# A graph layer with a two-expert FFN: 24 raw rows instead of 36, the table before the edge checks, a 19th gathered tile, and a reordered list schedule

## What was changed

One tile more is gathered (308 chunks instead of 292) and one less is dense; the gathered units are now one single tile and nine pairs, the dense ones three pairs. Two batches instead of three are gathered from x. VectorE makes the table in one go after a first pass over the dense tiles' edges; the other edge checks come behind it, are in part merged, and of the counts for the dense tiles only the first is made ahead of the table. The edge loads are cut and reordered. The schedule gets other start times and durations. The branch on the flag has its two arms swapped (the flag's test is turned round), which is left out below.

```diff
-G_TILES = 18
+G_TILES = 19
...
-RAW_BATCHES = 3
+RAW_BATCHES = 2
...
 
-GATHERED = [Unit("G", i, 2 * i, 2, PAIR) for i in range(8)]
-GATHERED += [Unit("G", 8 + i, 16 + i, 1, P) for i in range(2)]
-DENSE = [Unit("D", 0, 18, 2, PAIR), Unit("D", 1, 20, 2, PAIR), Unit("D", 2, 22, 1, P),
-         Unit("D", 3, 23, 2, P + TAIL)]
+GATHERED = [Unit("G", 0, 0, 1, P)] + [Unit("G", i, 2 * i - 1, 2, PAIR) for i in range(1, 10)]
+DENSE = [Unit("D", 0, 19, 2, PAIR), Unit("D", 1, 21, 2, PAIR), Unit("D", 2, 23, 2, P + TAIL)]
 WINDOWS = [-(-u.tok // WIN) for u in DENSE]
...
+CHECK0 = G_NODES // STEP - 5
+N_CHECK = N_CHUNKS - CHECK0
 assert N_EDGES == N_NODES * P // STEP and max(WINDOWS) < THRESH
...
     done, units = {}, []
-    now, clock, gather = 42.0, 2.0, {}
+    now, clock, gather = 34.0, 3.4, {}
     batches = [(b,) for b in range(N_BATCHES)]
     for b, i in [(b, i) for b in range(N_BATCHES) for i in range(QUADS)]:
-        if (b, i) == (RAW_BATCHES, 0):
-            clock = 48.0
         clock += 1.25 * len(quad(b, i))
-        gather[b] = clock + 3.0 if b >= RAW_BATCHES else 40.0
+        gather[b] = clock + 3.0 if b >= RAW_BATCHES else 37.0 + 5.0 * b
     pieces = []
...
-            t = 24.0 + 0.65 * (REC0[v] + g // 4 * BLOCK + BLOCK)
+            t = 24.0 + 0.75 * (REC0[v] + g // 4 * BLOCK + BLOCK)
...
-            return 1.45 if name == "batch" else 0.95
+            return 1.65 if name == "batch" else 1.13
...
-        return {"mult": 0.86 * half, "merge": 0.5 * len(batches_of(u)), "lin": 1.72 * half,
-                "turn": 0.44 * half, "l1a": 2.2 * half, "l1b": 1.75 * half, "l1c": 1.75 * half,
-                "l2": 1.9 * half, "tgt": 0.25, "spr": 0.86 * half, "l3": 3.2 * half}[name]
+        return {"mult": 0.86 * half, "merge": 0.48 * len(batches_of(u)), "lin": 1.86 * half,
+                "turn": 0.65 * half, "l1a": 2.75 * half, "l1b": 1.9 * half, "l1c": 1.9 * half,
+                "l2": 2.1 * half, "tgt": 0.35, "spr": 1.0 * half, "l3": 3.8 * half}[name]
...
-        ACT_TILES = (3, 3, 3, 2, 2, 2, 1)
-        ACT_ROWS = 10
+        ACT_TILES = (3, 3, 3, 3, 3, 3, 1)
+        ACT_ROWS = 8
...
             sp.dma_start(src_first[:, :], src[:, 0:RAW_BATCHES * BATCH]).then_inc(s_first_src, 16)
+            sp.dma_start(dst_i[:, CHECK0:N_CHUNKS - 1], dst[:, CHECK0:N_CHUNKS - 1]).then_inc(s_dense_edges, 16)
             for g, (t0, n) in enumerate(groups):
                 if n == 4:
                     sp.dma_start(x_sb[:, t0:t0 + n, :],
                                  x[t0 * P:(t0 + n) * P, :].rearrange("(t p) d -> p t d", p=P)
                                  ).then_inc(s_x[g], 16)
-                    if g == 0:
-                        sp.dma_start(dst_i[:, 0:N_CHUNKS - 1], dst).then_inc(s_edges, 16)
-                    if g == 1:
-                        sp.dma_start(w_all[:, 0:N_CHUNKS - 1], wgt).then_inc(s_edges, 16)
-                        sp.dma_start(nxt_i[:, 0:N_CHUNKS - 1], nxt).then_inc(s_nxt, 16)
+                    if g == 3:
+                        sp.dma_start(dst_i[:, 0:CHECK0], dst[:, 0:CHECK0]).then_inc(s_edges, 16)
                 else:
...
+            sp.dma_start(nxt_i[:, 0:N_CHECK - 1], nxt[:, CHECK0:N_CHUNKS - 1]).then_inc(s_nxt, 16)
             sp.dma_start(src_all[:, 0:N_CHUNKS - 1], src).then_inc(s_src, 16)
+            sp.dma_start(w_all[:, 0:N_CHUNKS - 1], wgt).then_inc(s_wgt, 16)
...
-                if i in (3, 5, 7, 8, 9):
+                if i in (4, 7, 8, 9):
...
             with pool.If(pool.value_load(flag[0:1, 0:1], min_val=0, max_val=1)):
+                for b in range(RAW_BATCHES, N_BATCHES):
+                    for i in range(QUADS):
+                        slot = b % RING * QUADS + i
+                        if b >= RING:
+                            pool.wait_ge(s_used[slot], b // RING)
+                        for pos, j in quad(b, i):
+                            c = b * BATCH + j
+                            pool.indirect_dma_start(
+                                rows[:, b % RING * BATCH + pos, :], None, table[:, :],
+                                bass.IndirectOffsetOnAxis(ap=src_all[:, c:c + 1], axis=0)
+                            ).then_inc(s_rows[slot], 16)
...
-            for v in range(len(DENSE)):
+            def count(v):
                 pe.wait_ge(s_smaller_n, v + 1)
                 pe.matmul(u.hid_ps[v % 2][:, v * THRESH:(v + 1) * THRESH], ones[:, :],
                           smaller_n[:, v, :], start=True, stop=True).then_inc(s_counted, 1)
+
+            pe.wait_ge(s_pad, 2)
+            count(0)
+            pe.wait_ge(s_edge, 1)
+            pe.matmul(u.tok_ps[:, 0:BASES], top_row[:, :],
+                      dst_f[:, 0:BASES * TRIPLE:TRIPLE], start=True, stop=True)
+            for g in range(4):
+                last = pe.matmul(u.mid_ps[SLOT * g:SLOT * (g + 1), 0:N_BATCHES], top_row[:, 0:SLOT],
+                                 dst_f[:, TRIPLE * g:BASES * TRIPLE:BATCH], start=True, stop=True)
+            last.then_inc(s_base, 1)
             pe.wait_ge(s_const, 7)
             pe.wait_ge(s_fault, 1)
             pe.transpose(u.mid_ps[0:1, 0:P], fault[:, :], ident[:, :]).then_inc(s_fault_t, 1)
+            for v in range(1, len(DENSE)):
+                count(v)
             pe.wait_ge(s_flag, 1)
 
             def select_batch(b):
...
+            def dense_edge_floats():
+                dve.wait_ge(s_dense_edges, 16 * 2)
+                dve.tensor_copy(dst_f[:, CHECK0:N_CHUNKS],
+                                dst_i[:, CHECK0:N_CHUNKS]).then_inc(s_dense_edge, 1)
+
+            def edge_floats():
+                dve.wait_ge(s_edges, 16)
+                dve.tensor_copy(dst_f[:, 0:CHECK0], dst_i[:, 0:CHECK0]).then_inc(s_edge, 1)
...
-                n = WINDOWS[v]
-                dve.tensor_tensor(begin_d[:, 0:n], begin_f[:, v, 1:n + 1], begin_f[:, v, 0:n],
-                                  ALU.subtract).then_inc(s_begin, 1)
-                dve.wait_ge(s_begin, 3 * v + 2)
-                dve.tensor_scalar(begin_d[:, 0:n], begin_d[:, 0:n], float(P), None,
-                                  ALU.subtract).then_inc(s_begin, 1)
-                dve.wait_ge(s_begin, 3 * v + 3)
-                dve.tensor_reduce(faults[:, 3 + v:4 + v], begin_d[:, 0:n], AX_X, ALU.max)
...
+                dve.wait_ge(s_edge, 1)
                 dve.wait_ge(s_base, 1)
-                dve.tensor_tensor(rel[:, :, :], dst_f[:, 0:BASES * TRIPLE].rearrange(
-                    "p (w t) -> p w t", t=TRIPLE),
-                    u.tok_ps[:, 0:BASES].unsqueeze(2).to_broadcast([P, BASES, TRIPLE]),
-                    ALU.subtract).then_inc(s_rel, 1)
-                for g in range(4):
-                    quarter = slice(SLOT * g, SLOT * (g + 1))
-                    last = dve.tensor_scalar(
-                        posn[quarter, :], u.tok_ps[quarter, g:BASES:4], part[quarter, :],
-                        float(BELOW - SLOT * g), ALU.add, ALU.add)
-                last.then_inc(s_posn, 1)
+                dve.scalar_tensor_tensor(
+                    out=rel[:, :, :], in0=dst_f[:, 0:BASES * TRIPLE].rearrange("p (w t) -> p w t", t=TRIPLE),
+                    scalar=(SLOT - 1) / 2,
+                    in1=u.tok_ps[:, 0:BASES].unsqueeze(2).to_broadcast([P, BASES, TRIPLE]),
+                    op0=ALU.subtract, op1=ALU.subtract).then_inc(s_rel, 1)
+                dve.wait_ge(s_ruler, 1)
+                dve.scalar_tensor_tensor(out=posn[:, :], in0=u.mid_ps[:, 0:N_BATCHES],
+                                         scalar=in_window[:, 0:1], in1=batch_at[:, :],
+                                         op0=ALU.add, op1=ALU.subtract).then_inc(s_posn, 1)
...
+                dve.scalar_tensor_tensor(out=crowded[:, 0:N_CHECK - 1], in0=dst_f[:, CHECK0:N_CHUNKS - 1],
+                                         scalar=float(WIN), in1=dst_f[:, CHECK0 + 1:N_CHUNKS],
+                                         op0=ALU.add, op1=ALU.subtract).then_inc(s_check, 1)
+                dve.wait_ge(s_nxt, 16 * 2)
+                dve.tensor_copy(nxt_f[:, :], nxt_i[:, :]).then_inc(s_check, 1)
                 dve.wait_ge(s_rel, 1)
-                dve.tensor_scalar(wrong[:, 0:G_CHUNKS],
-                                  rel[:, :, :].rearrange("p w t -> p (w t)")[:, 0:G_CHUNKS],
...
-                dve.tensor_reduce(faults[:, 0:1], away[:, 0:N_CHUNKS], AX_X, ALU.max, apply_absolute_value=True)
-                dve.wait_ge(s_check, 3)
-                dve.tensor_reduce(faults[:, 1:2], wrong[:, 0:G_CHUNKS], AX_X, ALU.max,
+                dve.tensor_reduce(faults[:, 1:2], rel[:, :, :].rearrange("p w t -> p (w t)")[:, 0:G_CHUNKS],
+                                  AX_X, ALU.max, apply_absolute_value=True)
+                dve.wait_ge(s_check, 4)
+                dve.tensor_tensor(falling, dst_f[:, CHECK0:N_CHUNKS], nxt_f[:, :],
+                                  ALU.subtract).then_inc(s_check, 1)
+                dve.tensor_reduce(faults[:, 0:1], away[:, 0:N_CHUNKS], AX_X, ALU.max,
```

(179 more changed lines are left out.)

19 lines of the change are left out of this document (5 added, 14 removed).

## What the kernel has to compute

```python
def _L0_gnn_ref(features, edge_src, edge_dst, edge_weight, W, b):
    msgs = features[edge_src] * edge_weight[:, None]
    agg = jax.ops.segment_sum(msgs, edge_dst, num_segments=N_NODES, indices_are_sorted=True)
    return jnp.einsum('ni,oi->no', agg, W) + b

def _L0_ffn_ref(x, sW1, sb1, sW2, sb2, sW3, sb3, eW1, eb1, eW2, eb2, eW3, eb3, gW, gb):
    all_out = _experts_mlp(x, eW1, eb1, eW2, eb2, eW3, eb3)   # 256 -> 128 -> 64 -> 256, 4 experts
    shared = _shared_mlp(x, sW1, sb1, sW2, sb2, sW3, sb3)     # 256 -> 256 -> 128 -> 256
    gates = jax.nn.softmax(x @ gW + gb, axis=-1)
    topv, topi = jax.lax.top_k(gates, TOPK)
    topw = jax.nn.softmax(topv, axis=-1)
    sel = jnp.take_along_axis(all_out, topi[:, :, None, :], axis=-1)
    return shared + jnp.sum(sel * topw[:, :, None, :], axis=-1)

x = x + _L0_gnn_ref(_layernorm(x, axis=-1), src, dst, edge_weight, W, b)
x = x + _L0_ffn_ref(_layernorm(x, axis=-1)[None], ...)[0]
```

## Baseline

| what | value |
|---|---|
| time, median of 3 (lowest to highest) | 465.12 us (463.72 to 465.51) |
| the profiled execution: time, span | 464.83 us, 463.0 us |
| PE busy | 373.4 us (81%) |
| POOL busy | 301.0 us (65%) |
| DVE busy | 254.5 us (55%) |
| ACT busy | 167.5 us (36%) |
| mean granted TensorE clock | 0.982 of full speed |

### Profiler output for the unedited kernel

How to read it: one execution, slowest core, us unless ns; L and a number is a source line. 1 busy time by engine, 2 the same in 40 slices (tenths; PEclk the granted TensorE clock), 3 DMA queues, 4 the chain that set the end, 5 groups by cost and what they waited for, 6 DMA issues and landing times.

```text
span 463.0 us, 8216 instructions
## 1 busy us (share of the span) xinstructions
PE 373.4 (81%) x2508; PEld 301.0 (65%) x2508; DVE 254.5 (55%) x993; ACT 167.5 (36%) x346; POOL 301.0 (65%) x303
## 2 busy tenths in 40 slices
PE   0101009898999999998999999999998989997986
PEld 0000005776888697777788878888786788875945
DVE  3987969569016656766253485227564733254323
ACT  1322482442013444434310453224354402435232
POOL 7777107777777777777778777777777777750000
PEclk9999999999999999999999999999998999998889
DMA  6969402333444344444443434343333343330000
GB/s 219 339 193 304 147 4 59 100 98 111 104 105 105 102 116 103 128 104 117 108 121 94 104 94 127 102 126 103 91 118 103 112 122 106 104 101 2 13 0 27
DMA packets 51977, 51.38 MB, mean 111 GB/s; under 512 B 31289, under 2 KB 42333, under 8 KB 51933
## 3 DMA queue, kind: packets, MB, share of 16 engines
q0 software_dynamic: 14016, 38.29, 28.4%
q1 hardware_dynamic: 34310, 9.35, 8.8%
q10 hardware_dynamic: 3606, 3.20, 2.1%
HBM read 44.41 MB, written 6.40 MB: 110 GB/s over the span
## 4 chain that ended last, share of the span: by engine, by line
PE 70%; DVE 17%; issue 7%; ACT 4%; DMA 2%; DVEq 0%; ACTq 0%
PE hid_ps L925 14%; PE agg_ps L876 12%; PE build_ps L864 8%; PE window_ps L831 7%; PE tok_ps L966 5%; PE agg_ps L849 3%; PE agg_ps L892 3%; PE tok_ps L964 3%; PE tok_ps L955 3%; DVE row_stats L1191 3%; PE hid_ps L934 3%; PE tok_ps L967 2%; PE mid_ps L911 2%; PE hid_ps L938 2%; DMA w_all<-in_wgt_tail 2%
## 5 line engine op out<-in xcount | busy, mean ns | idle before, releaser
L638 POOL DMA_INDIRECT rows<-normalised_rows,src_all x256 | 264.2, 1032 | 99.8 <-issue 77.8
L876 PE MATMUL agg_ps<-dense,xn_all 128*128 128x256 f32 (+2 forms) x400 | 75.3, 340 | 1.8 <-ACT dense L704 1.8
L876 PEld LDWEIGHTS agg_ps<-dense,xn_all 128*128 128x128 f32 x400 | 64.7, 190 | 9.5 <-ACT dense L704 2.4
L831 PE MATMUL window_ps<-rows,select 128*32 128x256 f32 x584 | 41.4, 414 | 18.5 <-DVE select L1246 18.5
L1318 DVE TENSOR_TENSOR x<-agg_ps,x_sb 128x512 f32<-128x512 f32 (+1 forms) x14 | 8.9, 632 | 74.3 <-issue 42.9
L864 PE MATMUL build_ps<-high_node,low_1h 128*128 128x125 f32 x334 | 46.2, 282 | 4.0 <-ACT dense L704 3.3
L864 PEld LDWEIGHTS build_ps<-high_node,low_1h 128*128 128x128 f32 x334 | 42.7, 195 | 9.4 <-issue 5.0
L925 PE MATMUL hid_ps<-xt,ew_sb 128*128 128x256 f32 (+2 forms) x224 | 46.4, 358 | 0.0
L752 ACT ACTIVATE h<-hid_ps,b_sb 128x256 f32<-128x256 f32 (+2 forms) x84 | 32.8, 443 | 35.3 <-PE hid_ps L925 33.7
L925 PEld LDWEIGHTS hid_ps<-xt,ew_sb 128*128 128x128 f32 x224 | 38.5, 192 | 7.3 <-issue 3.3
L612 POOL DMA_INDIRECT rows<-in_x,src_first x36 | 34.7, 963 | 10.9 <-issue 10.9
(11 more groups left out here) (141 smaller groups left out, 565.5 us busy)
## 6 DMA issues: line engine op xcount, KB each, us to landing
rows<-normalised_rows,src_all POOLq DMA_INDIRECT x256, 2.8
x_sb<-in_x SPq DMA_DIRECT2D x6, 512.0 KB, 12.0
normalised_rows<-xn_all ACTq DMA_DIRECT2D x6, 512.0 KB
records<-in_rec SPq DMA_DIRECT2D x172, 1.5 KB, 2.5
out<-y SPq DMA_DIRECT2D x10, 256.0 KB
rows<-in_x,src_first POOLq DMA_INDIRECT x36, 4.1
ew_sb<-in_ew SPq DMA_DIRECT2D x1, 512.0 KB
out<-y SPq DMA_DIRECT2D x4, 128.0 KB
```

The lines of the kernel that those rows point to most:

```text
L638: pool.indirect_dma_start(rows[:, b % RING * BATCH + pos, :], None, table[:, :], bass.IndirectOffsetOnAxis(ap=src_all[:, c:c + 1], axis=0) ...
L831: last = pe.matmul(window_ps[SLOT * g:SLOT * (g + 1), 0:D], select[:, b % RING, j, :], rows[:, b % RING * BATCH + pos, :], start=(i == 0), ...
L876: last = pe.matmul(dense_ps[:, k * PAIR:k * PAIR + tok], xn_all[:, h, k * P:(k + 1) * P], dense[:, h, 0:tok], start=(h == 0 and k == 0), s ...
```

## Measured

The kernel now needs 2.8% less time.

The changed kernel takes 450.91 us (median of 4, 450.83 to 454.79) against 464.9 us; the ratio is 0.9723, with a 95% interval of 0.9667 to 0.9778. It is 14 us faster, where 7 us were forecast. The profiled execution's span is 449.1 us (463.0 us before). A few executions of a kernel are slower, at a lower granted clock; the ratios leave them out, and so do the times given for the experiments.

A forecast was written before the change was run, and what follows sets the result against it. GpSimd's gathers and TensorE together were taken to pace the kernel. Gathers starting 28.7 us earlier, 37.4 us of added gathers less about 4, and a shorter tail gave a 456 us span; with 1.8 us more, 458 us, range 445 to 467.

The forecast's parts named there:

- Gathers start near 42 us: Start of the table gathers: with counting dropped and two raw batches, they begin near 42 us instead of 70.7, 28.7 us gained.
- 28 more gathers: GpSimd's gathers: 284 for 256 at 1.337 us add 37.4 us; fewer VectorE one-hots may save about 4 us.
- The tail shrinks: After the last gather: one final pair merges about 8 us later and takes some 32 us more, span ending near 456 us.
- TensorE and GpSimd pace the kernel together: Whole kernel before: GpSimd issues gathers one at a time, never stopping for TensorE later, while TensorE fills gaps with dense work.
- the tile leaves TensorE off the path: TensorE's dense work: 26 fewer build matmuls of 282 ns (7.3 us) and about as much multiplying take it off the path.
- The way to the other side: Start of gathers: VectorE, waiting for edge lists, checks late; gathers begin at 50 us, end near 467 us; slower given 0.15.

## Afterwards

### Why the prediction was right in its direction, and half the size

The cause of the measured outcome: the changed kernel is paced by GpSimd's row gathers, and the early start, the 19th tile and the new start times and durations from which the list schedule makes its order (the new durations, below) together made the kernel shorter. With 21 of the 284 gathers left out and TensorE's work the same, the time fell from 450.9 to 427.05 us; with 142 matmuls more on TensorE (9.0 us of busy time) and the gathers the same, it stayed at 451.71 us. The kernel before was paced by TensorE, by its trace: TensorE was busy 300.7 of the 312.7 us from 100 us to the last gather (284.9 of 312.6 us in the changed kernel), and the chain that ended last was 70% TensorE; and with its 18 tiles, gathers that started 30 us earlier did not make it faster (466.96 and 472.05 us). No run took work off TensorE alone there. The change moved a tile from TensorE to GpSimd, and the early start of the gathers made room for it. Neither did it alone in the runs that were made:

| early start | 19th tile | new durations | time, us | ratio to before (95%) |
|---|---|---|---|---|
| yes | no | no | 472.05 | 1.0119 (1.0042 to 1.0195) |
| yes | no | yes | 466.96 | 1.0040 (1.0007 to 1.0073) |
| no | yes | no | 476.40 | 1.0234 (1.0141 to 1.0327) |
| yes | yes | no | 459.34 | 0.9878 (0.9830 to 0.9927) |
| yes | yes | yes | 450.91 | 0.9723 (0.9667 to 0.9778) |

Without the early start the 19th tile's gathers end near 423 us instead of 413 us. Without the tile, with the new durations, TensorE's dense work ends at 434 us, long after the last gather at 391 us. So an early start is worth nothing at 18 tiles, in orders that were not made for it, and about 17 us at 19 (476.40 to 459.34, old durations); the tile is worth about 15 us with everything else there (by the ratios 1.0040 and 0.9723), the new durations 7 to 8 us. The new durations in the kernel before were not run, nor an order made for 18 tiles and the early start.

Part of what the order decides is TensorE's clock. With the 19th tile and the early start but the old durations, the same 2362 matmuls were busy 363.0 us instead of 354.9 us. With the 19th tile alone they were busy 369.6 us (2354 matmuls), at a mean granted clock of 0.953; so that run never had the full relief of TensorE, 18.5 us, and says less about the tile than its ratio suggests.

The steps of the prediction, one by one:

- *Gathers start near 42 us because the checks' verdict falls near 40 us.* The time was right (40.4 us) by luck, for its reason was wrong. The verdict was there at 35.4 us; the gather waited for the last store of the table, issued at 27.86 us and on its way for 10.91 us. So an earlier verdict would not start the gathers earlier; a table that is stored earlier might, which was not tried.
- *28 more gathers cost 37.4 us, less about 4 us.* The 284 took 371.2 us between first and last issue, 1.312 us a step against 1.337 us before: 7 us less, where faster slow gathers were to save 4 us. The last one was to be done near 417 us and was done at 412.6 us. With the start this is 4.4 us of the 6.9 us by which the span was forecast too long.
- *The tail shrinks, since one pair ends where two single tiles followed each other.* The forecast was 39 us from the last gather to the end (its two parts, 8 us to the merge and 32 us from there, add up to 40); 36.5 us were measured (412.6 to 449.1 us), the other 2.5 us. The merge came 4.9 us after the gather, and 31.6 us followed. The cause named is not enough: with the same pair at the end and the old durations, the last window came at 422.65 us, 13 us after the last gather, because TensorE was still at the previous pair's layers, and the tail was 47.5 us. The new durations put the last window at 414.47 us, 0.14 us after its rows. The prediction left the schedule out altogether. With the old durations the kernel gained 1.2%, some 6 us, which is nearly the 7 us forecast; that is luck too, since the gathers were done at 409.3 us instead of 417 us and the tail was longer.
- *TensorE and GpSimd pace the kernel together, and the tile leaves TensorE off the path.* The second half held (142 matmuls more for 0.8 us). The first half failed: that the gather never stopped for TensorE was read as two engines in step, but a gather that isn't held up says only that it keeps ahead. At 18 tiles the gathers could start 30 us earlier and nothing was gained. The prediction's sum had no term for TensorE: by its terms that run has 16 gathers less than the changed kernel (21 us) and the tail of before (50 us instead of 39 us), and ends some 10 us ahead of it; it ended 16 us behind it. What the tile takes off TensorE was miscounted as well: 52 build matmuls went (334 to 282), not 26, and 11.1 us of multiplying; the builds' busy time fell by 5.2 us (7.3 us forecast), since one took 291 ns instead of 282.
- *The way to the other side, 467 us: a late verdict, with gathers from 50 us, because VectorE waits for the edge lists first.* It did wait: the first statistics begin at 7.03 us instead of 5.17 us. But the groups then followed each other every 2.5 us instead of 6.2 us.

The range, 445 to 467 us, held the time; the forecast gain of 7 us is half of the 14 us measured. What two raw batches do apart from the table's new order wasn't tried, nor were two single tiles at the end of the changed order.

The Trainium skill, "Perfetto Trace Analysis", section "DMA Instruction — SWDGE (GPSIMD)", says that the profiled end of a gather issued by GpSimd is when its descriptors are made, not when its data has moved. The trace agrees: an instruction takes 0.946 us (median), its rows land 2.8 us after issue, and the next begins after 0.3 us all the same. So these gathers were paced by their issue, 1.25 us for one that isn't lengthened, and not by their transfers.

### What to carry to other kernels

Before crediting an earlier start, ask which engine has work left when the early one is done: an engine that never waits may still not be the pace, nor does the longest chain prove it, and taking some per cent of one engine's work away, or adding some to the other, tells it in one run each. Where two engines share a load, a gain on one is collected only by moving load to it; and near balance the order of the other engine's work decides how long the tail is, and how much of that work is done at the full clock.

### What the runs showed of the hardware

A gather's instruction can be more than twice as long when it begins while VectorE runs an elementwise operation on two tensors in SBUF. The timeline of the changed kernel (GpSimd and VectorE):

```profile
276.30 0.67 DVE L1319 TENSOR_TENSOR low_1h<-iota,lo_f 128x512 f32<-128x512 f32 x1
276.75 2.23 POOL L637 DMA_INDIRECT rows<-normalised_rows,src_all  x1 [0.30 <-issue]
276.90 0.66 DVE L1323 TENSOR_TENSOR high_node<-high_1h,node_1h 128x500 f32<-128x500 f32 x1
277.49 0.67 DVE L1332 TENSOR_TENSOR x_sb<-x_sb,gnn_b_sb 128x512 f32<-128x512 f32 x1
...
287.42 0.67 DVE L1449 TENSOR_TENSOR y<-tok_ps,x 128x512 f32<-128x512 f32 x1
287.69 0.95 POOL L637 DMA_INDIRECT rows<-normalised_rows,src_all  x1 [0.30 <-issue]
```

The gather at 276.75 us begins inside three such operations that follow each other until 278.16 us and takes 2.23 us; the one at 287.69 us begins inside an operation of the same size that has one input in PSUM, and takes 0.95 us. Over all 284 gathers the mean is 1007 ns against a median of 946 ns, which adds 17 us (284 times 61 ns) to the engine that paces the kernel; that VectorE causes all of it is argued from the trace, and no run took it apart. All 36 gathers of the 284 that took over 1.1 us began while VectorE was at work; the 143 that began while it was idle took 0.95 us at most. The Trainium skill, "SBUF — State Buffer", section "Who interferes with whom", says that a VectorE instruction with two SBUF inputs contends with a GpSimd instruction that reads SBUF; the rows of both gathers agree, for a gather takes its row numbers from src_all in SBUF.

Eight of TensorE's matmuls took almost twice as long behind a wait. In the run with the early start, the 19th tile and the old durations, TensorE waited 3.21 us for VectorE, and from 434.3 to 439.6 us the granted clock was 0.50 of full speed (the lower of its two levels, 1.2 of 2.4 GHz). The wait, the eight hidden-layer matmuls that were slow, and that stretch (granted clock in the third column from the end):

```profile
432.64 1.06 PE L923 MATMUL mid_ps<-ident,xn 128*128 128x128 f32 x4 [3.21 <-DVE xn L1364]
...
436.11 3.67 PE L945 MATMUL hid_ps<-xt,sw_sb 128*128 128x256 f32 x8
```

```profile
434.30:439.60 5.30, 5.21 (x16) 4.57 (x17) 2.02 (x13) 1.52 (x3) 0.00 (x0) 0.50 0.00 0
```

In the changed kernel TensorE did other work in place of that wait, and the same eight matmuls took 1.97 us, in a stretch with a granted clock of 1.00 (430.6 to 436.0 us):

```profile
430.65 1.97 PE L943 MATMUL hid_ps<-xt,sw_sb 128*128 128x256 f32 x8
```
